# Rotary attention core: scores two pairs ahead, the causal mask added by TensorE, one maximum over both heads' banks

### What does this kernel compute?

```python
def _L1_attn_ref(x, Wq, Wk, Wv, Wo):
    ...
    q = split_heads(x @ Wq.T)
    k = split_heads(x @ Wk.T)
    v = split_heads(x @ Wv.T)
    q = _apply_rope(q)
    k = _apply_rope(k)
    scores = jnp.einsum('bhtd,bhsd->bhts', q, k) * scale
    causal = jnp.triu(jnp.ones((T, T), dtype=bool), k=1)
    scores = jnp.where(causal[None, None], -jnp.inf, scores)
    attn = jax.nn.softmax(scores, axis=-1)
    out = jnp.einsum('bhts,bhsd->bhtd', attn, v)
    out = out.transpose(0, 2, 1, 3).reshape(B, T, N_HEADS * HEAD_DIM)
    return out @ Wo.T
```

### Which lines change?

Scores run two pairs ahead of the logits in place of one. The two heads' scores of a query block go to two adjacent banks, with two such pairs of banks in turn (four banks in place of three), and one TensorE matmul for each query block and head, of the unit matrix with a 128 x 128 block that holds -2^100 above the diagonal and 0 elsewhere, adds the causal mask in PSUM. VectorE then takes the maximum of both heads with one plain reduction for each query block, in place of one instruction for each head that adds a mask, negates and reduces. The maximum keeps its sign; the constant that multiplies it in the key rows becomes -1. The turns use one bank in place of two, and the staged rows and the keys have four buffers in place of three. The order on TensorE, ScalarE and VectorE is rearranged, and the copies of the output on VectorE move to two pairs later.

```diff
+    AHEAD = 2
...
-        rows_ = [sb(f"rows{j}", [P, TB, 2, 2, 64], F32R) for j in range(3)]
+        rows_ = [sb(f"rows{j}", [P, TB, 2, 2, 64], F32R) for j in range(4)]
         unit = sb("unit", [P, P], F32R)
-        cmask = sb("cmask", [P, S])
+        hide_f = sb("hide_f", [P, P])
+        hide = sb("hide", [P, P], F32R)
         qa = [sb(f"qa{j}", [P, S], F32R) for j in range(2)]
-        kk = [sb(f"kk{j}", [P, S], F32R) for j in range(3)]
+        kk = [sb(f"kk{j}", [P, S], F32R) for j in range(4)]
         qb = [sb(f"qb{j}", [P, S], F32R) for j in range(2)]
-        junk = sb("junk", [P, 4, S])
-        neg_max = [sb(f"neg_max{j}", [P, 2, TB]) for j in range(2)]
+        high_max = [sb(f"high_max{j}", [P, 2, TB]) for j in range(2)]
...
-            nc.gpsimd.affine_select(out=cmask[:, P * (TB - 1):S], in_=cmask[:, P * (TB - 1):S], compare_op=ALU.is_ge, fill=MASKED,
-                                    base=0, pattern=[[-1, P]], channel_multiplier=1).then_inc(mask_ready, 1)
+            nc.gpsimd.affine_select(out=hide_f[:], in_=hide_f[:], compare_op=ALU.is_ge, fill=-2.0 ** 100, base=0, pattern=[[-1, P]],
+                                    channel_multiplier=1).then_inc(mask_cut, 1)
+            gp.wait_ge(mask_cut, 1)
+            nc.gpsimd.tensor_copy(hide[:], hide_f[:]).then_inc(mask_ready, 1)
...
-                if t >= 2:
-                    pe.wait_ge(t_copied, t - 1)
+                if t:
+                    pe.wait_ge(t_copied, t)
                 s = 1 if what == "k" else 0
                 for i in range(TB):
-                    ins = nc.tensor.transpose(bank[5 + t % 2][:, P * i:P * i + P].bitcast(F32R),
-                                              rows_[n % 3][:, i, s].rearrange("p h d -> p (h d)"), unit[:])
+                    ins = nc.tensor.transpose(bank[6][:, P * i:P * i + P].bitcast(F32R),
+                                              rows_[n % 4][:, i, s].rearrange("p h d -> p (h d)"), unit[:])
                 ins.then_inc(turned, 1)
...
-            def score(n, x):
-
-                it, h = divmod(x, 2)
-                a = 6 * n + x
-                if x == 0:
+            def score(n, it):
+
+                a = 3 * n + it
+                if it == 0:
                     pe.wait_ge(t_copied, turn_index("qa", n) + 1)
-                if a >= 3:
-                    pe.wait_ge(maxed, a - 2)
-                at = slice(64 * h, 64 * h + RQ)
+                if a >= 2:
+                    pe.wait_ge(maxed, a - 1)
                 for r, col in a_parts[it]:
-                    ins = nc.tensor.matmul(bank[a % 3][:, col:col + P * (r + 1)], qa[n % 2][at, P * r:P * r + P],
-                                           kk[n % 3][at, 0:P * (r + 1)], start=True, stop=True)
+                    for h in range(2):
+                        at = slice(64 * h, 64 * h + RQ)
+                        nc.tensor.matmul(bank[2 * (a % 2) + h][:, col:col + P * (r + 1)], qa[n % 2][at, P * r:P * r + P],
+                                         kk[n % 4][at, 0:P * (r + 1)], start=True, stop=False, skip_group_check=True)
+                for r, col in a_parts[it]:
+                    for h in range(2):
+                        ins = nc.tensor.matmul(bank[2 * (a % 2) + h][:, col + P * r:col + P * r + P], unit[:], hide[:],
+                                               start=False, stop=True, skip_group_check=True)
                 ins.then_inc(scored, 1)
...
             pe.wait_ge(unit_ready, 1)
-            for n in range(2):
+            pe.wait_ge(mask_ready, 1)
+            for n in range(3):
                 turn("k", n)
                 turn("qa", n)
-            for x in range(6):
-                score(0, x)
+                if n < AHEAD:
+                    for it in range(3):
+                        score(n, it)
+            turn("qb", 0)
             for n in range(NP):
-                more, ahead = n + 1 < NP, n + 2 < NP
+                more, ahead = n + AHEAD < NP, n + 3 < NP
                 q = n // 2 - 1
                 if more:
-                    for x in range(3):
-                        score(n + 1, x)
-                turn("qb", n)
-                if more:
-                    score(n + 1, 3)
+                    score(n + AHEAD, 0)
                 logits(n, 0)
-                if ahead:
-                    turn("k", n + 2)
+                if n + 1 < NP:
+                    turn("qb", n + 1)
                 if n % 2 == 0 and q >= 0:
                     times_v(q, (0,))
                 if more:
-                    score(n + 1, 4)
+                    score(n + AHEAD, 1)
                 logits(n, 1)
                 if ahead:
-                    turn("qa", n + 2)
+                    turn("k", n + 3)
                 if n % 2 == 0 and q >= 0:
-                    times_v(q, (1,))
+                    times_v(q, (1, 2, 3))
+                elif q >= 0:
+                    turn_o(q)
                 if more:
-                    score(n + 1, 5)
+                    score(n + AHEAD, 2)
                 logits(n, 2)
-                if n % 2 == 0 and q >= 0:
-                    times_v(q, (2, 3))
-                elif n % 2 and q >= 0:
-                    turn_o(q)
+                if ahead:
+                    turn("qa", n + 3)
             times_v(NQD - 1, range(TB))
             turn_o(NQD - 1)
...
             for n in range(NP):
-                ahead = n + 2 < NP
+                ahead = n + 3 < NP
                 q = n // 2 - 1
-                copy("qb", n)
                 exp(n, 0)
+                if n + 1 < NP:
+                    copy("qb", n + 1)
                 if n % 2 and q >= 0:
                     copy_ot(q)
-                if ahead:
-                    copy("k", n + 2)
                 exp(n, 1)
                 if ahead:
-                    copy("qa", n + 2)
+                    copy("k", n + 3)
                 exp(n, 2)
+                if ahead:
+                    copy("qa", n + 3)
             copy_ot(NQD - 1)
...
-            def row_max(n, x):
-                it, h = divmod(x, 2)
-                a = 6 * n + x
+            def row_max(n, it):
+                a = 3 * n + it
                 if a >= 2:
                     dv.wait_ge(maxed, a - 1)
-                if x == 0 and n >= 2:
+                if it == 0 and n >= 2:
                     dv.wait_ge(max_set, n - 1)
-                wait_apart(dv, scored, a + 1)
-                for m, (r, col) in enumerate(a_parts[it]):
-                    wd = P * (r + 1)
-                    ins = nc.vector.tensor_tensor_reduce(out=junk[:, 2 * (a % 2) + m, 0:wd], in0=bank[a % 3][:, col:col + wd],
-                                                         in1=cmask[:, S - wd:S], scale=-1.0, scalar=-MASKED, op0=ALU.add, op1=ALU.min,
-                                                         accum_out=neg_max[n % 2][:, h, r:r + 1])
+                dv.wait_ge(scored, a + 1)
+                for r, col in a_parts[it]:
+                    ins = nc.vector.tensor_reduce(high_max[n % 2][:, :, r], banks[:, 2 * (a % 2):2 * (a % 2) + 2, col:col + P * (r + 1)],
+                                                  AX.X, ALU.max)
                 ins.then_inc(maxed, 1)
 
             def split_max(n):
-                dv.wait_ge(maxed, 6 * n + 6)
-                high_part(nc, max_bits[n % 2][:], neg_max[n % 2][:]).then_inc(max_split, 1)
+                dv.wait_ge(maxed, 3 * n + 3)
+                high_part(nc, max_bits[n % 2][:], high_max[n % 2][:]).then_inc(max_split, 1)
...
             split(0)
-            dv.wait_ge(mask_ready, 1)
-            for x in range(6):
-                row_max(0, x)
             for n in range(NP):
-                more = n + 1 < NP
-                if more:
-                    row_max(n + 1, 0)
+                for it in range(3):
+                    row_max(n, it)
                 split_max(n)
-                if more:
-                    row_max(n + 1, 1)
+                if n % 2 and n // 2 >= 2:
+                    copy_o(n // 2 - 2)
                 set_max(n)
-                if more:
-                    for x in range(2, 6):
-                        row_max(n + 1, x)
                 if n % HP == 2 and n // HP + 1 < B:
                     split(n // HP + 1)
-                if n % 2 and n // 2 >= 1:
-                    copy_o(n // 2 - 1)
+            copy_o(NQD - 2)
```

More of the change, by code:

```diff
@@ L2165, in rotary_core @@
         o_t = [sb(f"o_t{j}", [P, S]) for j in range(2)]
-        mask_filled, mask_ready = sem("rc_mask_filled"), sem("rc_mask_ready")
+        mask_filled, mask_cut, mask_ready = sem("rc_mask_filled"), sem("rc_mask_cut"), sem("rc_mask_ready")
         unit_ready, rows_set, rows_zeroed = sem("rc_unit_ready"), sem("rc_rows_set"), sem("rc_rows_zeroed")
@@ L2179, in turn_index @@
             if what == "qb":
-                return 4 + sum(3 if m + 2 < NP else 1 for m in range(n))
-            base = 2 * n if n < 2 else turn_index("qb", n - 2) + 1
```

(76 more changed lines are left out.)

### What did one profiled run look like?

One profiled execution on the slowest core, in us unless ns is written; L12 is line 12 of the kernel. 1 busy time (PEld: TensorE's weight loads), 2 busy tenths in 40 slices (PEclk: granted clock), 3 DMA queues, 4 the chain that ended last, 5 costly groups with the idle time before them and its releaser, 6 DMA issues. The chain is left out here.

```text
span 3297.6 us, 55464 instructions
## 1 busy us (share of the span) xinstructions
PE 2703.5 (82%) x17336; PEld 2295.9 (70%) x17336; DVE 2368.9 (72%) x5500; ACT 1456.7 (44%) x3375; POOL 1216.6 (37%) x1455
## 2 busy tenths in 40 slices
PE   3898767999856888888867999887888766999855
PEld 2786456999755777777756999774444456999742
DVE  4685277888765999999973888764443376888777
ACT  2221045777421222222224777532444245777424
POOL 0431033222434777777731322344333133222420
PEclk8898588999976999999988999887666778999977
DMA  3400000000001000000000111000000000000000
GB/s 99 154 1 5 16 1 14 14 13 13 15 2 58 20 20 20 20 19 0 1 15 18 40 32 32 24 14 1 1 1 1 1 16 10 17 13 13 15 27 26
DMA packets 54149, 67.53 MB, mean 20 GB/s; under 512 B 10283, under 2 KB 39283, under 8 KB 53974
## 3 DMA queue, kind: packets, MB, share of 16 engines
q1 hardware_dynamic: 53974, 65.35, 6.5%
HBM read 63.16 MB, written 12.66 MB: 23 GB/s over the span
## 5 line engine op out<-in xcount | busy, mean ns | idle before, releaser
L1315 PEld LDWEIGHTS bank<-ca_v_all,ca_c_prob_t 128*128 128x128 f32 x2560 | 348.1, 193 | 12.9 <-DVE ca_c_prob_t L1440 1.1
L1315 PE MATMUL bank<-ca_v_all,ca_c_prob_t 128*128 128x64 f32 x2560 | 350.5, 268 | 0.4 <-DVE ca_c_prob_t L1440 0.3
L1372 ACT ACTIVATE ca_c_prob<-ca_c_logit_neg,ca_c_max_h 128x128 f32<-128x128 f32 (+3 forms) x512 | 288.7, 564 | 139.3 <-DVE ca_c_max_h L1421 133.2
L1421 DVE CUSTOM_DVE_ANT_0 ca_c_logit_neg<-bank,ca_c_bias,ca_c_null_h 128x128 f32<-128x128 f32 (+3 forms) x512 | 279.4, 546 | 37.5 <-PE bank L1304 36.8
L1440 DVE COPY ca_c_prob_t<-bank 128x128 f32<-128x128 f32 (+3 forms) x512 | 251.2, 491 | 66.6 <-PE bank L1328 48.5
L1993 ACT ACTIVATE mf_sig<-mf_glu 128x512 f32<-128x512 f32 x128 | 81.1, 633 | 453.1 <-DVE mf_glu L2076 452.9
L2039 POOL TENSOR_TENSOR mf_gated<-mf_glu,mf_sig 128x512 f32<-128x512 f32 x128 | 189.5, 1481 | 183.2 <-ACT mf_sig L1993 183.2
L2387 DVE CUSTOM_DVE_ANT_0 rc_junk<-bank,rc_cmask 128x512 f32<-128x512 f32 (+3 forms) x256 | 119.8, 489 | 178.3 <-issue 142.3
L1328 PE MATMUL bank<-ident,ca_c_prob 128*128 128x128 f32 x1280 | 231.4, 279 | 2.7 <-ACT ca_c_prob L1372 2.7
L1928 PE MATMUL bank<-mf_tt_high,mf_w_high 128*128 128x512 f32 x512 | 209.5, 409 | 21.3 <-POOL mf_w_low L2020 19.2
L2087 DVE TENSOR_TENSOR mf_hid<-mf_gated,mf_lin 128x512 f32<-128x512 f32 x128 | 224.9, 1757 | 0.0
(11 more groups left out here) (492 smaller groups left out, 8190.4 us busy)
## 6 DMA issues: line engine op xcount, KB each, us to landing
bias_copies<-bias_tables SPq DMA_DIRECT2D x2, 5120.0 KB, 32.7
ca_c_bias<-bias_copies SPq DMA_DIRECT2D x32, 256.0 KB, 2.7
Y<-c_mlp_w SPq DMA_DIRECT2D x16, 512.0 KB, 4.3
mf_raw<-L_ffn_mlp_w SPq DMA_DIRECT2D x8, 512.0 KB, 5.7
ba_c_bias<-fside_16xSxS SPq DMA_DIRECT2D x16, 256.0 KB, 2.7
ba_c_bias<-fside_16xSxS SPq DMA_DIRECT2D x16, 192.0 KB, 2.5
X<-x SPq DMA_DIRECT2D x1, 2048.0 KB, 8.5
mc_xt<-c_x_transposed SPq DMA_DIRECT2D x4, 512.0 KB, 5.2
```

The costliest lines, as they stand in the source:

```text
L1315: ins = nc.tensor.matmul(bank[4 + blk % 2][:, DH * r:DH * r + DH], prob_t[:, u % 2, P * c:P * c + P], v, start=c == 0, stop=c == r)
L1372: nc.scalar.activation(prob[:, u % 4, 0:wd], logit_neg[:, u % 4, 0:wd], ACT.Exp, bias=max_h[j][:, n:n + 1], scale=-1.0, accum_out=sum_h[j] ...
L1421: nc.vector.tensor_tensor_reduce(out=logit_neg[:, u % 4, 0:wd], in0=score_bank[u % 3][:, 0:wd], in1=bias_of(j, r), scale=-(dh ** -0.5) if ...
```

### What were the times without the change?

| what | value |
|---|---|
| median of 3 runs | 3300.12 us (3295.14 to 3301.02) |
| the profiled execution's own time | 3299.32 us |
| its span in the trace | 3297.6 us |
| TensorE (PE) busy | 2703.5 us, 82% |
| VectorE (DVE) busy | 2368.9 us, 72% |
| ScalarE (ACT) busy | 1456.7 us, 44% |
| GpSimd (POOL) busy | 1216.6 us, 37% |
| first and last maximum of the rotary core | 2271.4 and 2589.6 us from the start of the span |

### What was expected?

TensorE was taken to bound the rotary core at 10.2 us a pair. Masks cancel the removed wait (10.1 us); clock 0.6 to 0.7 gives 8.7, saving 1.5 us over 32 pairs, 48 us: 3252 us, 8 in 10 between 3190 and 3312.

### Did it help?

Change in run time: +0.26%.

| | before | after |
|---|---|---|
| median of 20 runs | 3299.35 us (3292.18 to 3305.63) | 3305.18 us (3297.66 to 3323.26) |
| ratio | 1 | 1.0026, 95% interval 1.0014 to 1.0037 |
| span of the profiled execution | 3297.6 us | 3308.6 us |
| rotary core in it, from the copy of the unit matrix to the last copy of row sums | 342.8 us | 355.9 us |

The change made the kernel about 0.3% slower. The profiled executions are 11.0 us apart, and the core alone is 13.1 us longer; the stages around it moved by 2 us the other way. So the whole of it is to be looked for in the core. The profiled execution after the change took 3310.28 us, 5 us above its median, so these 13.1 us are more than the 5.8 us by which the medians differ.

What follows compares the result with a forecast made beforehand.

Steps and rivals of the forecast that it cites:

- added masks that cancel it: Rotary core, TensorE: masks add about 1.5 us a pair against the removed 1.48 us wait; 10.1 us against 10.2.
- TensorE sets the pace: Rotary core: TensorE bounds each pair of heads at 10.2 us; ScalarE works 4.4 us, VectorE at most 8 x 0.69 us.
- the wait for the split maximum goes: Turn of the second query rows: its wait, 1.48 us a pair, vanishes because the maximum is scored a pair earlier.
- TensorE is then without a gap: Rotary core: with the split maximum's wait removed, 1.48 us a pair, TensorE has no idle gap left.
- turns waiting for the copy of the turn before them: Single turn bank: each turn waits for the previous turn's copy, which has time behind an exp; no size given.
- The price of a mask: TensorE in the core: eight masks a pair cost about 1.5 us, from four turns in 0.75 us at low clock.
- the 8.7 us of TensorE work a pair: Rotary core: about 8.7 us of each 10.2 us pair is TensorE work, at a granted clock of about 0.6.
- The clock: Rotary core: without the idle gap, TensorE's mean granted clock rises from about 0.6 to about 0.7.
- the gain of 48 us: Rotary core: the higher clock saves 1.5 us a pair, 48 us over 32 pairs.
- The way to the other side: Rotary core: clock stays 0.6, masks cost 0.25 us each, short turn-bank wait; 10.7 us a pair, 3316 us; slower: 0.19.
- VectorE is off the path: VectorE in the core: shorter maxima, 0.69 us for one head's 512 columns plus a readout, have a pair of slack.

### Why was the prediction wrong?

The forecast was 3252 us, by a removed wait, added masks that cancel it, and a clock that rises; the kernel went to 3305 us, slower by 0.26%.

**The main cause.** TensorE sets the pace in the rotary core, and the change gives it 256 full-array mask matmuls (they take all 128 rows of the array, a head's scores 48) that keep it busy for 71.4 us, while the wait that it takes away was worth 45.9 us, of which a new wait takes back 21.2 us. With the mask matmuls alone taken out the kernel takes 3229.5 us, and with the mask added by VectorE again, all else as changed, 3229.48 us: 2.0% faster than before, at nearly the same clock (0.58 and 0.62 in the core). The rest of the change gained; the masks took more than the gain. In the two profiled executions, at an unchanged clock of 0.59, TensorE is busy for 38.3 us more and idle for 25.2 us less, and the core is 13.1 us longer. What the masks cost depends on the clock: with the turns of keys and query rows moved earlier, every mask kept and the clock at 0.76, the kernel took 3238.0 us.

**That TensorE sets the pace** was right. In 250 us of the core ScalarE waited for TensorE's logits for 98.3 us ahead of the wide exps, and for 45.1 us before the change.

**That the wait for the split maximum goes** was right: 45.9 us over the core before, none after. The step that said TensorE is then without a gap failed. The change ends a pair with a turn of query rows and begins the next with the score that reads them, so TensorE stands for 0.68 us until ScalarE has copied them, 21.2 us in the core. The prediction had looked at turns waiting for the copy of the turn before them, which cost only 2.8 us, and not at a score waiting for its own copy.

**The price of a mask** was sized too low. It was taken from the turns, of the same shape: four in 0.75 us, 1.5 us for the eight masks of a pair. The trace shows 2.28 us a pair at the low clock, and 71.4 / 32 = 2.2 us on average. A mask's weights load in 283 ns on average, a turn's in about 173; with mask and unit matrix in bfloat16 a load takes 116 ns, the masks 42.5 us in place of 71.4, and the kernel 3286.8 us. A shape is not a price: the type and the kind of matmul belong to it. (The sum was also off by a little: 8.7 us of work and 1.5 us of masks make 10.2 us a pair, not 10.1, which moves the forecast by under 2 us.)

**A gain that was not forecast** kept the loss small: the prediction carried the 8.7 us of TensorE work a pair over unchanged. With the masks left out, the same 1472 matmuls as before keep TensorE busy for 239.1 us in place of 280.6 us, 7.5 us a pair, at nearly the same clock (0.58 and 0.59). Most of it is in the scores, which went from 92.3 to 63.2 us busy in the changed kernel, as the two heads now stand side by side: in 250 us, 49 scores of 256 columns kept TensorE busy for 27.2 us before, no two of them at once, and 46 for 11.4 us after, two at a time. The Trainium skill says in "TensorE: Matmul & The Clock Gate", Part 3 (packing small matmuls), that matmuls of small depth on distinct row groups run at the same time; the trace agrees, with the busy time at half of the sum of the durations (46 of 492 ns in 11.4 us).

**The clock**, which was to bring the gain, was the decisive step that failed: "Without the idle gap I expect the stage's mean clock to rise to about 0.7". It stayed at 0.59, and so the gain of 48 us never came. Its condition was not met, as a new gap of 0.68 us stands in each pair; and a run without that gap shows that its going would not have been enough. The mechanism exists. With the turns of keys and query rows moved earlier and every matmul kept, the core's clock was 0.76 and the kernel took 3238.0 us; with a wait of 0.7 us a pair added to that, the clock was 0.54 and the kernel took 3326.3 us. But it is not a matter of idle time alone. With more than half of the new wait covered by a swap of the last logits with the turn (21.2 to 8.7 us) the clock stayed at 0.58 (3295.5 us). With the query rows turned a pair ahead, so that TensorE had no idle time in the middle of the core, and the change's order of work, the clock went back and forth (0.84 in one 50 us window, 0.53 in another, 0.67 over the core, in an execution of 3261.1 us); the median was 3276.8 us, 25 us above the forecast. Which part of the order holds it up is open.

**The way to the other side** was named nearly as it came: masks at 0.25 us each and a short wait at an unchanged clock, 10.7 us a pair. It was 0.28 us each (71.4 / 256), a wait of 0.68 us, and 10.6 us a pair; its chance had been put at 0.19. That the total agrees is in part luck: the wait was another one than the one named, it was longer than the sum leaves room for, the masks took 2.2 us a pair in place of 2.0, and the gain in the scores, which was not counted, made up for it.

**That VectorE is off the path** was right, and it speaks against the change: a masked maximum on VectorE instead of masks on TensorE, with the new order, cost nothing (3229.48 us against 3229.5 us with no mask).

### What carries over to other kernels?

Before work is moved from one engine to another, see which of the two ends the waits: here VectorE had time for the mask, and TensorE paid for it at once. After a wait is removed by looking ahead, read the new order for the next one of its kind, a producer that stands right in front of its consumer. And a gain that is to come from the clock is the least sure term of a sum; one order of the same matmuls was worth 2% more than another.

### What did the runs show of the hardware?

A small wait can cost some four times its length through the clock: a wait of about 0.7 us added to each pair, 20.1 us in the core (8.7 us net of the waits that it took the place of), came with 77.6 us more busy time for the same 1728 matmuls, as the mean clock fell from 0.76 to 0.54, and the core took 86.3 us longer. TensorE's granted clock moves between its two levels within a pair. In the changed kernel, in windows of 2 us (us, TensorE busy, granted clock, DMA):

```profile
2402.00:2404.00 2.00, 1.30 (x9) 1.00 0.00 0
2404.00:2406.00 2.00, 2.00 (x13) 0.63 0.00 0
2406.00:2408.00 2.00, 2.00 (x13) 0.50 0.03 8
...
2418.00:2420.00 2.00, 2.00 (x14) 0.50 0.00 0
2420.00:2422.00 2.00, 2.00 (x26) 0.60 0.00 0
2422.00:2424.00 2.00, 1.51 (x14) 1.00 0.00 0
```

It was at 2.4 GHz (1.00) through the idle gap at 2402 us and fell to 1.2 GHz (0.50) some 2 us behind it, in the midst of scores and masks that kept TensorE busy all the time; it rose again towards the end of the product with v (2419.60 to 2421.97 us). And idle time is not needed for it to stay low: the one kernel with none in the middle of the core had 0.53 in a window in which TensorE was busy for 50.00 of 50 us.
